# The last norm computed inside the second attention stage, the expert weights on ACT's queue, and a shorter list of constants to wait for in the lookup stage

### Which function is being tuned?

```python
def _layernorm(x, axis=-1, eps=1e-05):
    m = jnp.mean(x, axis=axis, keepdims=True)
    v = jnp.var(x, axis=axis, keepdims=True)
    return (x - m) / jnp.sqrt(v + eps)
...
h = _L0_tok_ref(x, ...)
h = h + _L0_attn_ref(_layernorm(h, axis=-1), ...)
h = h + _L0_ffn_ref(_layernorm(h, axis=-1), ...)      # lookup: 64 tiles of 8 features, a spline cell per token
h = h + _L1_attn_ref(_layernorm(h, axis=-1), ...)     # 16 heads of 32, causal
h = h + _L1_ffn_ref(_layernorm(h, axis=-1), ...)      # top 2 of 8 experts by x @ gate_w, plus a shared expert
```

### What was edited?

The lookup stage counts its three large loads in a semaphore of their own, and waits for it only ahead of the first use of them. The second attention becomes one straight pipeline of eight sequences instead of first, loop and last; statistics, variance and normalisation of each sequence are events in it, x is stored to xs there, and the load of the next h comes after those. The expert stage loads x from xs instead of normalising h2, and the two expert weights are issued by ACT at its start instead of by SyncE after the first store of x. The diff, cut to its core:

```diff
@@ -1322,8 +1323,8 @@
                 load_h(0)
                 more = [(wqkv[:], a["wqkv"]), (bqkv[:], a["bqkv"].partition_broadcast(P)), (bout[:], a["bout"].partition_broadcast(P))]
                 for to, of in more:
-                    sp.dma_start(to, of).then_inc(consts, 16)
-                assert len(loads) + len(more) == 7
+                    sp.dma_start(to, of).then_inc(weights, 16)
+                assert len(loads) == 4 and len(more) == 3
                 load_h(1)
 
                 def store_h(s):
@@ -1356,7 +1357,7 @@
...
-                pool.wait_ge(consts, 7 * 16)
+                pool.wait_ge(consts, 4 * 16)
 
                 def spread_choice(s):
                     pool.wait_ge(delta_ready, s + 1)
...
+                    if s == 0:
+                        pool.wait_ge(weights, 3 * 16)
                     pool.wait_ge(x_ready, s + 1)
                     pool.tensor_tensor(h[s % 2][:], h[s % 2][:], bout[:].unsqueeze(1).to_broadcast([P, NT, D]), ALU.add).then_inc(biased, 1)
 
...
-                dve.wait_ge(consts, 7 * 16)
+                dve.wait_ge(consts, 4 * 16)
                 dve.tensor_reduce(lookup[:, 2 * NCELL:2 * NCELL + 1], ps[1][0:NTILE, 0:P], AX.X, ALU.max,
                                   negate=True).then_inc(lookup_ready, 1)
...
+                dve.wait_ge(weights, 3 * 16)
                 for s in range(B):
                     more = s + 1 < B
...
-                pe.wait_ge(consts, 7 * 16)
+                pe.wait_ge(consts, 4 * 16)
 
                 def turn_choice(s):
...
+                pe.wait_ge(weights, 3 * 16)
                 for s in range(B):
                     more = s + 1 < B
...
-        H_STORE, H_LOAD = PRODUCT_TAKEN[-1] + 1, LAG + 18
+        STATS, AGGR, APPLY = [n + 2 for n in PRODUCT_TAKEN], PRODUCT_TAKEN[-1] + 4, [PRODUCT_TAKEN[-1] + 8 + t for t in range(NT)]
+        H_STORE, X_STORE, H_LOAD = PRODUCT_TAKEN[-1] + 1, APPLY[-1] + 2, APPLY[-1] + 4
 
         def sb(name, shape, dt=F32):
             return ctx.enter_context(nc.sbuf_tensor("b_" + name, shape, dt))
@@ -1644,7 +1650,7 @@
 
         ps = [ctx.enter_context(nc.psum_tensor(f"b_ps{i}", [P, T], F32)) for i in range(8)]
         at = Attention(nc, ctx, sem, "at", H1, DH1, False, scratch["q1"], scratch["k1"], carried["sp"], carried["pool"],
-                       ((0, 1), (2, 3), 4, 5, 6), H_STORE + 1)
+                       ((0, 1), (2, 3), 4, 5, 6), H_LOAD + 1, B)
         at.buffers(sb, "at")
         PRODUCT_BANK = 7
         ident, causal = keep["square"][:, 0], keep["square"][:, 1]
...
+        x = sb("x", [P, NT, D])
+        power = sb("power", [P, NT])
+        nm = Norm(sem, "ln", 1, carried)
+        nm.buffers(sb, "ln")
...
+        whole = Sequence(0, 0, first=True, last=True)
+
+        def at_last(do):
+
+            def event(g):
+                if g % at.per_seq == at.per_seq - 1:
+                    do(g // at.per_seq)
+            return event
+
+        def at_tile(do, t):
+            return at_last(lambda q: do(q, t))
...
-                each_sequence(sp, lambda seq: attend_sp(sp, at, seq))
-                sp.wait_ge(h_out, B * 16 + 1)
+                attend_sp(sp, at, whole)
+                sp.wait_ge(h_out, B * 16)
+                sp.wait_ge(x_out, B * 16)
...
             @block.gpsimd
             def _(pool):
-                each_sequence(pool, lambda seq: attend_pool(pool, at, seq))
+                pool.memset(power[:], -0.5).then_inc(pool_set, 1)
+                pool.wait_ge(pool_set, 4)
+                attend_pool(pool, at, whole, [(AGGR + 1, at_last(lambda q: norm_pool(pool, nm, power, q, 0)))])
 
             @block.scalar
             def _(act):
-                act.sem_inc(h_out, 1)
-
                 def load_v(b, z):
-                    act.dma_start(v[z][:].rearrange("p t n -> p (t n)"), scratch["v1"][ds(b, 1), z].rearrange("a p n -> (a p) n")).then_inc(v_in[z], 16)
+                    act.dma_start(v[z][:].rearrange("p t n -> p (t n)"), scratch["v1"][b, z]).then_inc(v_in[z], 16)
+
+                def load_h(b):
+                    act.dma_start(h[:].rearrange("p t n -> p (t n)"), scratch["h1"][b]).then_inc(h_in, 16)
 
                 load_v(0, 0)
                 load_v(0, 1)
-
-                def sequence(seq):
-                    def next_values(g):
-                        n = g // at.groups
-                        if g % 2 and (n < 0 or not seq.last):
-                            load_v(seq.b + n + 1, g % at.groups // 2)
-
-                    def store_h(g):
-                        n = g // at.groups
-                        if g % at.groups == at.groups - 1:
-                            after(act, h_done, seq, NT, n * NT + NT)
-                            act.dma_start(scratch["h2"][ds(seq.b + n, 1)].rearrange("a p n -> (a p) n"),
-                                          h[:].rearrange("p t n -> p (t n)")).then_inc(h_out, 16)
-
-                    def this_h(g):
-                        n = g // at.groups
-                        if g % at.groups == 0:
-                            after(act, h_out, seq, 16, n * 16, 1)
-                            act.dma_start(h[:].rearrange("p t n -> p (t n)"), scratch["h1"][ds(seq.b + n, 1)].rearrange("a p n -> (a p) n"))                                .then_inc(h_in, 16)
-
-                    attend_act(act, at, ps, seq, [(TAKE, next_values), (H_LOAD, this_h), (H_STORE, store_h)])
-
-                each_sequence(act, sequence)
+                load_h(0)
+
+                def next_values(g):
+                    if g % 2 and g // at.per_seq + 1 < B:
+                        load_v(g // at.per_seq + 1, g % at.per_seq // 2)
+
+                def store_h(q):
+                    act.wait_ge(h_done, q * NT + NT)
+                    act.dma_start(scratch["h2"][q], h[:].rearrange("p t n -> p (t n)")).then_inc(h_out, 16)
+
+                def store_x(q):
+                    act.wait_ge(x_ready, q * NT + NT)
+                    act.dma_start(scratch["xs"][q].rearrange("(t p) n -> p t n", p=P), x[:]).then_inc(x_out, 16)
+
+                def next_h(q):
+                    if q + 1 < B:
+                        act.wait_ge(x_ready, q * NT + NT)
+                        act.wait_ge(h_out, q * 16 + 16)
+                        load_h(q + 1)
+
+                attend_act(act, at, ps, whole, [(TAKE, next_values), (H_STORE, at_last(store_h)), (X_STORE, at_last(store_x)), (H_LOAD, at_last(next_h))])
 
             @block.vector
             def _(dve):
@@ -1717,54 +1745,62 @@
                 dve.tensor_copy(ident_b[:], ident).then_inc(ready, 1)
                 dve.tensor_copy(mask_b[:], causal).then_inc(ready, 1)
 
-                def sequence(seq):
-                    def take_product(t):
-                        def take(g):
-                            if g % at.groups == at.groups - 1:
-                                n = g // at.groups * NT + t
-                                after(dve, o_psum, seq, NT, n + 1)
-                                if t == 0:
-                                    after(dve, h_in, seq, 16, g // at.groups * 16 + 16)
-                                dve.tensor_tensor(h[:, t], ps[PRODUCT_BANK][:], h[:, t], ALU.add).then_inc(h_done, 1)
-                        return take
-
-                    def out_free(g):
-                        if g % at.groups == 0 and g >= 0:
-                            after(dve, o_psum, seq, NT, g // at.groups * NT)
-
-                    attend_dve(dve, at, ps, seq, lambda g: o[:, g % at.groups], out_free,
-                               [(PRODUCT_TAKEN[t], take_product(t)) for t in range(NT)])
-
-                each_sequence(dve, sequence)
+                def take_product(q, t):
+                    dve.wait_ge(o_psum, q * NT + t + 1)
+                    if t == 0:
+                        dve.wait_ge(h_in, q * 16 + 16)
+                    dve.tensor_tensor(h[:, t], ps[PRODUCT_BANK][:], h[:, t], ALU.add).then_inc(h_done, 1)
+
+                def statistics(q, t):
+                    dve.wait_ge(h_done, q * NT + t + 1)
+                    dve.bn_stats(nm.stats[:, t], h[:, t]).then_inc(stats_ready, 1)
+
+                def variance(q):
+                    dve.wait_ge(stats_ready, q * NT + NT)
+                    carry_wait(dve, carried["dve"])
+                    for t in range(NT):
+                        dve.bn_aggr(nm.mv[:, t], nm.stats[:, t]).then_inc(mv_ready, 1)
+                    dve.wait_ge(mv_ready, q * NT + NT)
+                    dve.tensor_scalar(nm.ve[:], nm.mv[:, :, 1], EPS, None, ALU.add).then_inc(nm.var, 1)
+
+                def apply(q, t):
+                    if t == 0:
+                        dve.wait_ge(nm.rstd, q + 1)
+                        if q > 0:
+                            dve.wait_ge(x_out, q * 16)
+                    dve.tensor_scalar(x[:, t], h[:, t], nm.mv[:, t, 0:1], nm.r[:, t:t + 1], ALU.subtract, ALU.mult).then_inc(x_ready, 1)
+
+                def out_free(g):
```

(73 more changed lines are left out.)

### What did one profiled run look like?

How to read it: one execution, slowest core, us unless ns; L and a number is a source line. 1 busy time by engine, 2 the same in 40 slices (tenths; PEclk the granted TensorE clock), 3 DMA queues, 4 the chain that set the end, 5 groups by cost and what they waited for, 6 DMA issues and landing times. The chain is left out here.

```text
span 3223.5 us, 43903 instructions
## 1 busy us (share of the span) xinstructions
PE 2710.5 (84%) x14520; PEld 1669.0 (52%) x14520; DVE 1786.2 (55%) x3340; ACT 962.4 (30%) x1971; POOL 925.3 (29%) x1480
## 2 busy tenths in 40 slices
PE   4666499999999995298998599999996879999998
PEld 3555365655565553144444255555553876665443
DVE  4444577777887774378787454444441664331323
ACT  2232065555555552011111033333331102221000
POOL 1110034345434443155454122212221012221322
PEclk8787599999999996599999779999997679999998
DMA  3232323122322220222332565554443623442433
GB/s 119 111 113 106 92 49 78 47 61 71 76 56 56 71 56 14 108 91 92 144 130 105 171 149 126 132 124 118 118 107 107 232 91 126 130 128 88 134 127 118
DMA packets 145673, 336.14 MB, mean 104 GB/s; under 512 B 22409, under 2 KB 34889, under 8 KB 135122
## 3 DMA queue, kind: packets, MB, share of 16 engines
q1 hardware_dynamic: 124370, 249.92, 26.5%
q10 hardware_dynamic: 9216, 46.14, 4.2%
q0 software_dynamic: 11904, 37.76, 4.1%
HBM read 195.85 MB, written 136.31 MB: 103 GB/s over the span
## 5 line engine op out<-in xcount | busy, mean ns | idle before, releaser
L307 DVE TENSOR_REDUCE c_at_mx<-c_ps 128x1 f32<-128x512 f32 (+3 forms) x704 | 430.8, 636 | 183.1 <-PE c_ps L231 181.5
L366 ACT ACTIVATE c_at_pt<-c_ps 128x512 f32<-128x512 f32 (+1 forms) x704 | 387.4, 560 | 379.7 <-PE c_ps L250 377.5
L351 POOL TENSOR_SCALAR_AFFINE_SELECT c_at_pt<-c_at_pt 128x128 f32<-128x128 f32 (+2 forms) x704 | 243.6, 353 | 516.1 <-ACT c_at_pt L366 510.0
L307 DVE TENSOR_REDUCE b_at_mx<-b_ps 128x1 f32<-128x512 f32 (+3 forms) x352 | 219.7, 640 | 309.2 <-PE b_ps L231 308.5
L1585 PE MATMUL l_ps<-l_wqkv,l_xt 128*128 128x512 f32 x768 | 354.0, 614 | 5.4 <-ACT l_xt L1417 5.4
L231 PE MATMUL c_ps<-c_at_k,c_at_q 96*128 96x512 f32 (+3 forms) x1024 | 356.3, 402 | 0.0
L250 PE MATMUL c_ps<-c_at_q,c_at_k 98*128 98x512 f32 (+1 forms) x704 | 312.0, 444 | 27.1 <-DMA c_at_q<-c_at_mxl 19.6
L366 ACT ACTIVATE b_at_pt<-b_ps 128x512 f32<-128x512 f32 (+1 forms) x352 | 195.4, 560 | 365.1 <-PE b_ps L254 354.6
L351 POOL TENSOR_SCALAR_AFFINE_SELECT b_at_pt<-b_at_pt 128x128 f32<-128x128 f32 (+2 forms) x352 | 125.5, 358 | 510.8 <-ACT b_at_pt L366 510.6
L1585 PEld LDWEIGHTS l_ps<-l_wqkv,l_xt 128*128 128x128 f32 x768 | 146.8, 197 | 179.2 <-issue 165.2
L228 PE MATMUL c_ps<-c_mask_b,c_ident_b 128*128 128x128 bf16 (+2 forms) x704 | 187.5, 266 | 46.8 <-DVE c_weigh L1054 46.8
(11 more groups left out here) (299 smaller groups left out, 4855.8 us busy)
## 6 DMA issues: line engine op xcount, KB each, us to landing
c_at_q<-q SPq DMA_DIRECT2D x192, 128.0 KB, 3.3
b_at_q<-q SPq DMA_DIRECT2D x96, 256.0 KB, 5.2
b_at_k<-k SPq DMA_DIRECT2D x96, 256.0 KB, 5.8
ye<-m_ye SPq DMA_DIRECT2D x72, 256.0 KB, 2.0
m_h<-h SPq DMA_DIRECT2D x16, 1024.0 KB, 7.1
h<-a_built SPq DMA_DIRECT2D x8, 1024.0 KB, 3.8
q<-a_qh SPq DMA_DIRECT2D x32, 256.0 KB, 2.0
q<-a_ql SPq DMA_DIRECT2D x32, 256.0 KB, 2.3
```

What stands on the lines that cost most here:

```text
L307: dve.tensor_reduce(to, of, AX.X, ALU.max, negate=True).then_inc(at.max, 1)
L351: pool.affine_select(diagonal, diagonal, [[0, len(heads)], [1, P]], ALU.is_ge, 0.0, base=0, channel_multiplier=-1).then_inc(at.kept, 1)
L366: act.activation(at.pt[:, x % RING, 0:w], ps[at.t_banks[x % len(at.t_banks)]][:, 0:w], ACT.Exp).then_inc(at.probs, 1)
```

### How fast was the old version?

| quantity | before |
|---|---|
| median of three runs | 3221.66 us (3219.75 to 3224.5) |
| the profiled execution, its time and its span | 3225.28 us, 3223.5 us |
| granted TensorE clock, mean of the span | 0.894 |
| PE, DVE, ACT, POOL busy | 84%, 55%, 30%, 29% |
| PE busy in 1880 to 2420 us (second attention) | 507.33 of 540 us, clock 0.96 |
| PE busy in 2490 to 2640 us (norm, gate, tables) | 124.03 of 150 us, clock 0.68 |
| loads of h2, 1024 KB each, from issue to landing | 7.1 us median |
| stores of x to xs, 1024 KB each | 5.2 us median |
| the two expert weights, 4096 KB each | 22.6 us median |

### What happened to the run time?

Run time stayed within half a per cent, down by 0.46%.

| quantity | before | changed |
|---|---|---|
| median of 20 runs each | 3222.74 us | 3207.19 us |
| lowest and highest run | 3214.3, 3227.99 | 3198.04, 3225.07 |
| ratio of the times, 95% interval | 1 | 0.9954 (0.9944 to 0.9965) |
| the profiled execution, its time and its span | 3225.28 us, 3223.5 us | 3214.49 us, 3212.8 us |
| granted TensorE clock, mean of the span | 0.894 | 0.900 |

The account below looks back on a forecast made before the run. The prediction took PE to set the pace in all three stages, judging each term by when PE gets its work. 3221.7 - 13.4 + 7 + 5.5 - 6 gave about 3215 us, range 3199 to 3231.

Parts of the forecast that it names:

- the lookup's start: Start of the lookup stage: without waiting for the large loads, PE's projections start about 13.4 us earlier.
- the second attention: Second attention stage: DVE's added norm work and the store of x outweigh moving h's load; 1 us per sequence, 7 slower.
- the stage boundary: After the second attention's last product: statistics, power, normalising and the store of x now come first, 5.5 us later.
- the expert stage: Expert stage: the 12.38 us stall for x goes, constants competing with the weights take 6.5 us more; net 6 less.
- the likeliest side: Whole kernel: chance of faster by over 0.2% 0.48, within 0.2% 0.28, slower by over 0.2% 0.24.
- the attention's loop cost nothing: Second attention: the loop form itself had no visible cost, so no gain was counted for removing it.
- the constants' delay: Start of the expert stage: the 8 MB of weights compete with the constants from the start, estimated 6.5 us more.
- The strongest way to the other side: Constants crawl behind the expert weights, 15 us more, and DVE's work costs 2.5 us a sequence; time about 3234 us.

### Why the time fell, and where the prediction was wrong

The prediction was 3215 us, from 13.4 us less at the lookup's start, 7 more in the second attention, 5.5 more at the stage boundary and 6 less in the expert stage. The measured 3207.19 us lies in its range of 3199 to 3231, and faster was the likeliest side. But the expert stage's term had the wrong sign, the second attention's missed one effect of 38 us and two of 20 and 11 us against it, which nearly cancel, and the total is near by that luck.

The main cause of the gain is the wait for constants at the start of the lookup stage. With only the three large loads there counted apart the kernel took 3205.35 us against 3221.33, 16.0 us less; the whole change gives 15.5. Before, DVE, PE and GpSimd waited for a count of seven loads though they needed four, and the chain behind the wait was serial. DVE waited 22.4 us before and 9.2 us in the changed kernel. This step of the prediction was right, in mechanism and in size.

All the rest of the change, the moved norm, the straight pipeline and the weights on ACT's queue, comes to about nothing, and not because its parts are small. Each row below is a step from one run or trace to the next. The last four are read from traces, and the second attention differed by 3 to 4 us between two traces of the same code. The maxima are the row maxima of each group's scores, which SyncE sends by DMA in two halves of 8 KB and PE waits for; h and x are a sequence ahead of the norm and behind it.

| part | us | from |
|---|---|---|
| load of h away from the DMA of the maxima | -38 | moved alone: 3183.24 against 3221.33 |
| DVE's norm work between the attention's steps | +20 | stage of 622.0 us with it (626.3 in a second trace), 601.9 without |
| straight pipeline and store of x | +11 | 601.9 against 591.2 with only the load moved |
| last norm and store ahead of the stage's end | +5 | 9.3 against 4.6 us |
| expert stage, first load to first gathered rows | +5 | 174.2 against 168.8 us |

The steps, one by one:

- Second attention, forecast 7 us slower; it was 6.5 us faster in the two traces shown, and between 6.5 us faster and 0.8 us slower over two traces of each form. The failed step is the sentence that moving the load of h helps the wait while the norm's steps and the store cost about as much again. I saw the load go out within 0.5 us of the maxima and the stall of 2.55 us that followed, but priced its removal by the stall alone. Each stall of 2.2 to 2.6 us was followed by a stretch at half clock, 0.57 on average over 7.5 us in one case. Without both a sequence took 69.0 us, not 74.5. With nothing but this load moved the kernel took 3183.24 us against 3221.33, so the term was worth some 38 us. Its counterpart was too small as well: the forecast had 1 us per sequence net, while DVE's work alone cost 20 us over the stage.
- That the attention's loop cost nothing was not contradicted: with it kept and the load of h moved, a sequence took 69.0 us, 66.8 of them with PE busy. That the straight form would cost nothing either was implied, and was wrong: written as one straight pipeline, with every event where it was and no norm, the stage made the kernel 7.5 us slower (ratio 1.002, 1.0011 to 1.003). What in it does so stays open.
- Stage boundary, forecast 5.5 us more: 4.7 in the trace. Right.
- Expert stage, forecast 6 us less by the end of a 12.4 us stall for x and 6.5 us more for the constants; it was 5.4 us more. The stall for x did go. The mis-sized term is the constants' delay, put at 6.5 us; it was 19.8 us. The weights were the cause: issued behind the constants, they let PE begin 14.8 us after the stage's first load and not 33.6. I had priced only the sharing of bandwidth. SyncE's own issuing was held up too, and the issue of the small gate weights took 9.07 us in place of 0.43. The trace shows it but not what held it. From 2463 to 2500 us ACT's queue had 52.8% of the DMA engines' time with 288 packets of 29 KB on average, and SyncE's 28.5% with 2370 packets of 1.6 KB. The Trainium skill, DMA: Bandwidth & Descriptors, section on queues, rings and completion order, says that each DMA engine takes turns between the queues that have work for it, packet by packet; the split agrees in that both moved at once and the small loads did not go first. ACT's part was well over half of the two; its larger packets may be why, which no run here shows.
- The strongest way to the other side named slow constants, 15 us more, and DVE work of 2.5 us per sequence. Both happened: the constants came 19.8 us later, and DVE's work cost some 2.5 us a sequence. The time fell all the same, since the moved load paid for them.

On the clock the rows of this case say: within the six loop sequences of the kernel before, each drop to 1.2 GHz came close behind the end of a stall of over 2 us, and with the load moved there was none in the same six. Shorter stalls went both ways. The clock stayed at 1.00 behind stalls of 0.97 us in the changed kernel and of 1.21 us with the load moved; it fell behind one of 1.32 us in the changed kernel and behind ones of 1.00 and 1.39 us without the norm's arithmetic. In the changed kernel it also fell once behind waits of 0.80 and 0.21 us for DVE. So the long stalls were each followed by a drop, and no length from which on a stall does it comes out of these rows. The Trainium skill, TensorE: Matmul & The Clock Gate, section on HAM oscillation, describes the same pattern, waits for a DMA between bursts of matmuls after which each burst starts at half clock. The traces agree: behind the wait of 2.63 us for the maxima PE ran at 0.57 of the full clock over 7.5 us.

What stays open: whether the load of h alone or only together with that of v, issued 2.4 us ahead of the maxima, caused the stalls, why the straight pipeline is slower, how its cost and that of the store of x share the 11 us, and what holds up SyncE's issues. The time gained by issuing the expert weights behind the constants is 6 to 8 us by the runs and 14 us by the stage's rows, and the runs don't separate it well from the changed kernel's.

### What carries over to other kernels?

Count loads by their first reader: one semaphore for everything makes the shortest chain wait for the largest transfer. When an edit moves a large DMA, look at which small, urgent DMA it stood beside; here that side effect was worth 38 us, more than twice the 16 us of the shorter wait for constants, and was to be had by one number. Price a stall of the matmul engine with the clock drop behind it, and before hanging work on a pipeline's steps ask whether that engine is already back to back in them, whatever its share of the stage is.

### What did the runs show of the hardware that was not expected?

- The second of two 8 KB transfers took 5.2 us to land with a 512 KB load issued 2.9 us and a 1 MB load issued 0.5 us ahead of it, and PE stalled by 2.2 to 2.6 us. It took 2.4 us with the first load alone and 2.8 us with the second alone, issued 2.8 us ahead, and 1.8 us with neither.
- With 8 MB in flight on ACT's queue, issues on SyncE's queue took 9.07 us and 6.65 us, against 0.43 us each with the weights held back until the constants had landed.
- Gains that act through the clock can be larger than the waits that they remove: 16.8 us of waits for the maxima went (24.0 to 7.2 us), and the stage became 37.3 us shorter (628.5 to 591.2 us).
